# Inverting I-N by 32x32 blocks in a rotation loop that is unrolled twice

**Profiler page.** The page is one execution under the profiler, slowest core; times in us unless marked ns, Lnnn a source line. Parts: engine busy times, 40 slices in busy tenths (PEclk is TensorE's granted clock), DMA queues, the critical chain, the costliest instruction groups (busy, mean ns, idle before and its releaser), DMA issues. The chain is left out here.

```text
span 2503.2 us, 42482 instructions
## 1 busy us (share of the span) xinstructions
PE 2032.3 (81%) x13740; PEld 1343.2 (54%) x13740; DVE 1521.6 (61%) x3741; ACT 1129.9 (45%) x2930; POOL 882.0 (35%) x997
## 2 busy tenths in 40 slices
PE   2767888764588888888888699999995049999997
PEld 0222333321488888888887355555553026666665
DVE  5898888851688888888888355555554003444443
ACT  1645666673355555555555255555552012222221
POOL 1111111100677777777777000000000732333221
PEclk9889999988799999999999899999997569999998
DMA  2000000002300000000000111121110242222220
GB/s 84 23 21 25 27 28 28 26 31 111 130 0 0 0 0 0 0 0 0 0 0 0 42 50 50 52 58 56 52 42 25 77 149 72 78 85 85 73 69 7
DMA packets 69316, 103.87 MB, mean 41 GB/s; under 512 B 15560, under 2 KB 58253, under 8 KB 68439
## 3 DMA queue, kind: packets, MB, share of 16 engines
q1 hardware_dynamic: 48531, 71.97, 8.7%
q0 software_dynamic: 20672, 30.38, 4.3%
HBM read 57.48 MB, written 49.98 MB: 43 GB/s over the span
## 5 line engine op out<-in xcount | busy, mean ns | idle before, releaser
L957 ACT ACTIVATE st_F<-st_ps_s 125x512 f32<-125x512 f32 x400 | 206.6, 604 | 126.1 <-PE st_ps_s L895 126.1
L1248 ACT ACTIVATE at_F<-at_ps_s 128x500 f32<-128x500 f32 x400 | 202.7, 599 | 129.2 <-PE at_ps_s L1124 129.2
L301 ACT ACTIVATE PQ<-pq 128x256 f32<-128x256 f32 x552 | 202.2, 366 | 109.6 <-PE pq L239 46.6
L1618 PE MATMUL ex_y<-ex_w,ex_hT 128*128 128x256 f32 (+1 forms) x1024 | 227.5, 380 | 0.0
L243 PE MATMUL pss<-ST,PQ 128*128 128x128 f32 x1104 | 217.2, 284 | 0.0
L1608 PE MATMUL ex_h<-ex_XT,ex_w 128*128 128x465 f32 (+1 forms) x512 | 211.1, 573 | 1.7 <-DMA ex_w<-in_w 1.7
L1618 PEld LDWEIGHTS ex_y<-ex_w,ex_hT 128*128 128x128 f32 (+1 forms) x1024 | 187.4, 185 | 32.5 <-issue 3.2
L1694 DVE TENSOR_TENSOR ex_yo<-ex_y,ex_b 128x256 f32<-128x256 f32 x64 | 27.2, 424 | 265.2 <-PE ex_y L1618 264.3
L303 ACT ACTIVATE ST<-pss 128x128 f32<-128x128 f32 x644 | 177.4, 276 | 13.8 <-PE pss L243 7.8
L1090 POOL TENSOR_TENSOR at_xs<-at_xs,aw_bp 125x512 f32<-125x512 f32 x25 | 31.9, 1277 | 430.3 <-DMA at_xs<-in_x 430.3
L237 PE MATMUL pq<-PQ 128*128 128x128 f32 x920 | 177.7, 275 | 0.0
(11 more groups left out here) (352 smaller groups left out, 4950.4 us busy)
## 6 DMA issues: line engine op xcount, KB each, us to landing
ex_w<-in_w SPq DMA_DIRECT2D x16, 1024.0 KB, 9.6
write_rows<-st_big SPq DMA_DIRECT2D x1, 7812.5 KB
ex_xr<-expert_rows SPq DMA_DIRECT2D x8, 903.0 KB
st_xs<-in_x POOLq DMA_DIRECT2D x50, 125.0 KB, 2.4
xT_tiles<-st_XK POOLq DMA_DIRECT2D x50, 125.0 KB, 2.4
at_xT<-xT_tiles SPq DMA_DIRECT2D x25, 250.0 KB
at_xs<-in_x SPq DMA_DIRECT2D x25, 250.0 KB
x_rows<-x SPq DMA_DIRECT2D x25, 250.0 KB
```

The source lines that it names most:

```text
L301: a.activation(PQ[x][(k + 1) % 2][:, 0:w, :].rearrange("p a b -> p (a b)"), pq[x][:, 0:w * P], ACT.Copy).then_inc(s_p[x], 1)
L957: a.activation(F[g][h][0:T, :], S[h][0:T, :], ACT.Square).then_inc(a_sq, 1)
L1248: a.activation(F[n % 2][h][:, :, :].rearrange("p g t -> p (g t)"), S[h][:, 0:2 * TW], ACT.Square).then_inc(a_sq, 1)
L1618: last = pe.matmul(p_y[n % 2][0:m, 0:C], hT[:, f, j * P:j * P + m], w2s[:, b, f, :], start=(f == 0), stop=(f == FC - 1))
```

**Old kernel.**

| | before |
|---|---|
| time, median of 3 runs | 2505.92 us (2505.61 to 2509.63) |
| profiled execution | 2504.91 us |
| its span | 2503.2 us |
| rotation loop, from the first to the last start of a transposition that begins a turn's inverse | 652.6 to 1372.1 us |
| turns of the loop | 46 (644 copies into ST, 14 per turn) |
| granted TensorE clock, mean of the span | 0.938 |

**Task.**

```python
def step(mat, t):
    i, j, theta = t
    c = jnp.cos(theta); s = jnp.sin(theta)
    ri = mat[i]; rj = mat[j]
    mat = mat.at[i].set(c * ri - s * rj)
    mat = mat.at[j].set(s * ri + c * rj)
    return (mat, None)
mat, _ = jax.lax.scan(step, jnp.eye(256), (src, dst, edge_weight))
return x @ mat.T
```

**Patch.** The products of the inverse are made on the four diagonal 32x32 blocks of N alone, with weights and outputs of 32 partitions each: a block of size 32 needs five levels, steps 1 to 4 squaring both N and its transpose (`out`) and both partial inverses (`acc`, kept in PSUM). Steps 5 to 8 join the four inverses to two of 64x64, and these to one of 128x128. All results of a step and block are copied to SBUF by one instruction of ScalarE, ten per block and turn. GpSimd's diagonal matrix and the product with ones become two transpositions of a broadcast column; GpSimd's copies of the parameters and its two one-hot matrices FT go away, and VectorE makes one one-hot `own` per block that serves both R and `chain_d`; the mask moves to a column of V that ScalarE multiplies in as a scale. I+N is no longer formed. The loop body stands twice, with `par`, `nxt`, `N`, `own` and `V` doubled, so that turns come in pairs. The core of the diff (old functions as shown above):

```diff
+    def body(i, b):
+        fetched(i + 2)
         g.wait_ge(s_setup, i * 2 + 2); g.sem_inc(s_go, 1)
-        g.tensor_copy(cur[:, :, :], nxt[:, :, :]).then_inc(s_cur, 1)
-        g.wait_ge(s_pard, i + 2); g.sem_inc(s_go, 1)
-        g.tensor_copy(parn[:, :, :], pard[:, :, :]).then_inc(s_par, 1)
-        g.wait_ge(s_cur, i + 1)
-        g.wait_ge(s_par, i + 2)
-        g.wait_ge(s_zr, i + 1); g.sem_inc(s_go, 1)
-        for x in X2:
-            g.tensor_scalar(zd[:, x, :], ident[:, :], parn[:, x, Z:Z + 1], None, ALU.mult).then_inc(s_zd, 1)
-        fetched(i + 2)
         g.wait_ge(s_wts, i + 1); g.sem_inc(s_go, 1)
         for x in X2:
-            g.tensor_scalar(r1[:, :], rowk[:, :], cur[:, x, 0:1], cur[:, x, 2:3], ALU.is_equal, ALU.mult).then_inc(s_gc, 1)
-            g.tensor_scalar(r2[:, :], rowk[:, :], cur[:, x, 1:2], cur[:, x, 3:4], ALU.is_equal, ALU.mult).then_inc(s_gc, 1)
-            g.wait_ge(s_gc, i * 4 + 2 * x + 2); g.sem_inc(s_go, 1)
+            g.tensor_scalar(r2[:, :], rowk[:, :], nxt[b][:, x, 1:2], nxt[b][:, x, 3:4], ALU.is_equal, ALU.mult).then_inc(s_gc, 1)
+            g.wait_ge(s_own, i * 2 + (x + 1)); g.sem_inc(s_go, 1)
+            g.tensor_scalar(r1[:, :], own[b][x][:, :], nxt[b][:, x, 4:5], None, ALU.mult).then_inc(s_gc, 1)
+            g.wait_ge(s_gc, i * 4 + (2 * x + 2)); g.sem_inc(s_go, 1)
             g.tensor_tensor(RR[x][:, :], r1[:, :], r2[:, :], ALU.add).then_inc(s_R, 1)
-            g.wait_ge(s_R, i * 2 + x + 1); g.sem_inc(s_go, 1)
-        for x in X2:
-
-            g.wait_ge(s_dl, i * 2 + (x + 1)); g.sem_inc(s_go, 1)
-            g.tensor_scalar(FT[x][:, :], row1[:, :], cur[:, x, 4:5], None, ALU.is_equal).then_inc(s_FT, 1)
-        g.wait_ge(s_FT, i * 2 + 4); g.sem_inc(s_go, 1)
-
-def chain_v(pe, x, i):
-
-    i2 = i * 2
-    pe.wait_ge(s_m, i2 + (x + 1))
-    pe.wait_ge(s_wts, i + 1)
-    pe.matmul(pv[:, 0:D], WT[:, x, 0, :], M[:, 0, :], start=True, stop=False)
-    pe.matmul(pv[:, 0:D], WT[:, x, 1, :], M[:, 1, :], start=False, stop=True).then_inc(s_v, 1)
-
-def chain_d(pe, x, i):
-
-    i2 = i * 2
-    pe.wait_ge(s_vs, i2 + (x + 1))
-    pe.wait_ge(s_FT, i2 + (x + 1))
-    for r in range(2):
-        last = pe.matmul(pd[r][:, 0:D + 1], FT[x][:, r * P:(r + 1) * P], V[:, :], start=True, stop=True)
-    last.then_inc(s_dl, 1)
+            g.wait_ge(s_R, i * 2 + (x + 2)); g.sem_inc(s_go, 1)
+    turns(g, body)
...
+    def put(out, lhsT, rhs, start=True):
+        return pe.matmul(out, lhsT, rhs, start=start, stop=True, skip_group_check=True)
+    def zrow(i, b, zx_done=None, vs_done=None):
+        pe.wait_ge(s_par, i + 1)
+        if zx_done is not None:
+            pe.wait_ge(s_zx, zx_done)
+            pe.wait_ge(s_vs, vs_done)
+        for x in X2:
+            last = pe.transpose(pv[:, D + x * P:D + (x + 1) * P], par[b][:, x, Z:Z + 1].to_broadcast([P, P]), ident[:, :])
+        last.then_inc(s_zr, 1)
+    def n_turned(x, i, b, kept_before=None):
+        pe.wait_ge(s_setup, i * 2 + (x + 1))
+        if kept_before is not None:
+            pe.wait_ge(s_ak[x], kept_before)
+        pe.transpose(pc[x][:, CNT:CNT + P], NN[b][x][:, :], ident[:, :]).then_inc(s_pe[x], 1)
+    def begun(x, i, b):
+        n, nt, out, acc = NN[b][x], NT[x], pc[x], pa[x]
+        pe.wait_ge(s_ak[x], i * STEPS + 1)
+        pe.sem_inc(s_pgo, 1)
+        for k in range(4):
+            r = blk(k)
+            put(out[r, 0:Q], nt[r, r], n[r, r])
+            put(out[r, Q:2 * Q], n[r, r], nt[r, r])
+            put(acc[r, 0:2 * Q], ident[r, r], eye2[r, :, :].rearrange("p o q -> p (o q)"))
+            put(acc[r, 0:Q], ident[r, r], nt[r, r], start=False)
+            last = put(acc[r, Q:2 * Q], ident[r, r], n[r, r], start=False)
+        last.then_inc(s_pe[x], 1)
+    def level(x, i, k):
+        q, out, acc = CQ[x], pc[x], pa[x]
+        pe.wait_ge(s_ak[x], i * STEPS + (k + 1))
+        pe.sem_inc(s_pgo, 1)
+        for m in range(4):
+            r = blk(m)
+            if k < 4:
+                put(out[r, 0:Q], q[r, 1, :], q[r, 0, :])
+                put(out[r, Q:2 * Q], q[r, 0, :], q[r, 1, :])
+                put(acc[r, 0:Q], q[r, 0, :], q[r, 2, :], start=False)
+                last = put(acc[r, Q:2 * Q], q[r, 1, :], q[r, 3, :], start=False)
+                continue
+            u = slice(CUT + m * Q, CUT + (m + 1) * Q)
+            put(out[r, u], ident[r, r], q[r, 2, :])
+            last = put(out[r, u], q[r, 0, :], q[r, 2, :], start=False)
+            if m < 3:
+                t = slice(CUT + P + (m % 2) * Q, CUT + P + (m % 2 + 1) * Q)
+                put(out[r, t], ident[r, r], q[r, 3, :])
+                last = put(out[r, t], q[r, 1, :], q[r, 3, :], start=False)
+        last.then_inc(s_pe[x], 1)
+    def joined(x, i, b, k):
+        n, nt, u, out = NN[b][x], NT[x], UT[x], pc[x]
+        t0 = P
+        pe.wait_ge(s_ak[x], i * STEPS + (k + 1))
+        pe.sem_inc(s_pgo, 1)
+        if k == 5:
+            for m in (0, 2):
+                put(out[blk(m), CXY:CXY + Q], n[blk(m + 1), blk(m)], u[blk(m + 1), blk(m + 1)])
+            last = put(out[blk(1), CXY:CXY + Q], nt[blk(0), blk(1)], u[blk(0), t0:t0 + Q])
+        elif k == 6:
+            for m in (0, 2):
+                put(out[blk(m), CUT + (m + 1) * Q:CUT + (m + 2) * Q], u[blk(m), t0:t0 + Q], XY[x][blk(m), 0:Q])
+            last = put(out[blk(1), CUT + P:CUT + P + Q], u[blk(1), blk(1)], XY[x][blk(1), 0:Q])
+        elif k == 7:
+            last = put(out[0:HALF, CXY:CXY + HALF], n[HALF:P, 0:HALF], u[HALF:P, HALF:P])
+        else:
+            last = put(out[0:HALF, CUT + HALF:CUT + P], u[0:HALF, t0:t0 + HALF], XY[x][0:HALF, :])
+        last.then_inc(s_pe[x], 1)
...
+    def chain_d(x, i, b):
+        pe.wait_ge(s_vs, i * 2 + (x + 2))
+        for r in range(2):
+            last = pe.matmul(pd[r][:, 0:D + 1], own[1 - b][x][:, r * P:(r + 1) * P], V[1 - b][x][:, :], start=True, stop=True)
+        last.then_inc(s_dl, 1)
...
+    def body(i, b):
+        for x in X2:
+            begun(x, i, b)
+        zrow(i + 1, 1 - b, i + 1, i * 2 + 1)
+        chain_v(0, i, b)
+        for k in (1, 2):
             for x in X2:
+                level(x, i, k)
+        chain_d(0, i, b)
+        for k in (3, 4):
+            for x in X2:
+                level(x, i, k)
         for x in X2:
+            joined(x, i, b, 5)
+        pe.wait_ge(s_zx, i + 2)
+        chain_v(1, i, b)
+        for k in (6, 7):
+            for x in X2:
+                joined(x, i, b, k)
+        chain_d(1, i, b)
         for x in X2:
+            joined(x, i, b, 8)
+        for x in X2:
+            n_turned(x, i + 1, 1 - b, (i + 1) * STEPS)
+        for x in X2:
+            pe.wait_ge(s_R, i * 2 + (x + 2))
             for r in range(2):
+                last = pe.matmul(pw[:, x * D + r * P:x * D + (r + 1) * P], RR[x][:, r * P:(r + 1) * P], UT[x][:, 0:P], start=True, stop=True)
         last.then_inc(s_wt, 1)
+    done = turns(pe, body)
...
+    def v_kept(x, i, b):
+        a.wait_ge(s_v, i * 2 + (x + 1))
+        a.activation(V[1 - b][x][:, 0:D], pv[:, 0:D], ACT.Copy, scale=V[1 - b][x][:, D:D + 1]).then_inc(s_vs, 1)
 
     def zrow_kept():
         a.activation(zx[:, :, :].rearrange("p a b -> p (a b)"), pv[:, D:2 * D], ACT.Copy).then_inc(s_zx, 1)
 
+    def kept(x, i, k):
+        a.wait_ge(s_pe[x], i * STEPS + (k + 1))
+        p = pc[x]
+        if k == 0:
+            out, src = NT[x][:, :], p[:, CNT:CNT + P]
+        elif k < 5:
+            out, src = CQ[x][:, :, :].rearrange("p (o f) q -> p o (f q)", o=2), pca[x][:, :, 0:2 * Q]
+        elif k in (5, 7):
+            out, src = UT[x][:, :], p[:, CUT:CUT + P + HALF]
+        elif k == 6:
+            out, src = XY[x][:, 0:Q], p[:, CXY:CXY + Q]
+        elif k == 8:
+            out, src = XY[x][0:HALF, :], p[0:HALF, CXY:CXY + HALF]
+        else:
+            out, src = UT[x][0:HALF, HALF:P], p[0:HALF, CUT + HALF:CUT + P]
+        a.activation(out, src, ACT.Copy).then_inc(s_ak[x], 1)
...
+    def body(i, b):
+        for x in X2:
+            kept(x, i, 1)
+        v_kept(0, i, b)
+        a.wait_ge(s_zr, i + 2)
+        a.wait_ge(s_setup, i * 2 + 2)
+        zrow_kept()
+        for k in range(2, 7):
             for x in X2:
+                kept(x, i, k)
+        v_kept(1, i, b)
+        for k in range(7, 10):
+            for x in X2:
+                kept(x, i, k)
         for x in X2:
+            kept(x, i + 1, 0)
         a.wait_ge(s_wt, i + 1)
         a.wait_ge(s_v, i * 2 + 2)
         a.activation(WT[:, :, :, :].rearrange("p x a b -> p (x a b)"), pw[:, :], ACT.Copy).then_inc(s_wts, 1)
+    done = turns(a, body)
...
+    def found(x, i, b):
+        base = i * 8 + 4 * x
+        zrow, p, n = zx[:, x, :], par[b], nxt[b]
         for k, q in enumerate((Z, QO, QL)):
+            last = v.scalar_tensor_tensor(q3[:, k, :], zrow, p[:, x, q:q + 1], zrow, ALU.is_lt, ALU.mult)
         last.then_inc(s_dc, 1)
+        v.wait_ge(s_dc, base + 1)
```

(206 more changed lines are left out.)

89 lines of the change are left out of this document (18 added, 71 removed).

**Outcome.** Run time went up by 11.6%.

The changed kernel takes 2797.86 us (median of 4 runs, 2789.96 to 2808.49) against 2506.78 us before: ratio 1.116, 95% interval 1.112 to 1.120. It is 291 us slower; 2446 us were forecast, in a range that ended at 2540 us.

What follows compares the result with a forecast made beforehand. VectorE's ring was taken to bound the loop, with the inverse just under it: 14.7 us a turn, less some of up to 0.9 us relief, taken as 14.3; 1.3 us less over 46 turns, 60 us, gives 2446 us, range 2390 to 2540.

Steps and rivals of the forecast that it cites:

- the ring of VectorE: In the loop, waits through m_update(1), chain_v(0), two ScalarE copies and VectorE set the turn: 14.3 us, 1.3 less.
- the relief: VectorE's second comparison, 802 against 344 ns for the same shape, gets faster through GpSimd's lighter work: up to 0.9 us per turn.
- The inverse must fit under that.: TensorE's ten steps of the tiled inverse, at 10 ns a small record, take 12 to 13 us, just under VectorE.
- blocks that are also cut to 32 rows do not overlap so: Rival, TensorE's small products: 30 ns a record, ten dependent steps about 18.5 us, 2640 us in all; slower had 0.24.

**Why the prediction was wrong.**

**Main cause.** The tiled products, in the order in which they stood, took TensorE's clock down. The changed kernel's loop ran at a granted clock of 0.66 on average against 1.00 before, and a turn took 21.91 us against 15.61. With four wide products per turn added (128x128 by 128x256, of constants that nobody reads) and the small ones left in their order, the clock was 0.98 and the time 2638.76 us, 159 us less than the 2797.86 us of the change, although the added work costs about 2.5 us a turn. (Four small products per block were joined to one in that run, which I count as 0.3 us a turn; that alone does not bring 159 us.) A turn of the changed kernel at the full clock is an estimate of 16.5 us, from a turn of another run with eight wide products added (21.55 us at a clock of 1.00, less eight times 0.63 us). So of the 284 us that 45 turns lost, about (16.5 - 15.61) x 45 = 40 us are the price of the small products at the full clock, less what the rest of the change gained, and about (21.91 - 16.5) x 45 = 243 us are the clock. By the run with four wide products a turn at the full clock would be 15.8 us, and the clock's share 275 us.

**What set it off: the order of the small products.** Products of one 32x32 tile stand four or five in a row. Records then start 20.8 ns apart on average at 2.4 GHz; going round the four tiles, 8.9 ns. With that order alone changed, and the same products, the kernel took 2509.91 us, within 0.2% of before, at a mean clock of 0.88: it gave back 288 of the 291 us, price and clock together. The clock fell in the same place in either order, behind a stretch of mostly small products, but in the better order it was back after about 7 us, while in the changed kernel most stretches at half lasted about 31. Why the order does that no run isolates. That TensorE waits at the end of that stretch cannot be all of it: in the better order it was busy for a smaller part of the loop (85% against 95%) and had the higher clock.

**Half right: the ring of VectorE.** The prediction took GpSimd out of the ring of waits that ends at VectorE, counted two sums against two one-hot rows and got 14.3 us a turn (14.7 without a relief of the comparisons by GpSimd's lighter work, 13.8 with all of it), and 2446 us. With everything of the change but the tiled inverse a turn was 14.90 us and the time 2478.03 us, 1.1% faster than before: 0.7 us a turn where 1.3 were forecast. The way did get shorter, with VectorE's wait for zx down from 2.46 to 1.7 us a turn. The term that was mis-sized is the relief: the second comparison fell from 802 to 398 ns there, 0.8 us a turn for both blocks, but the first rose from 344 to 486 ns and the other three from 366 to 432 ns, 0.7 us a turn, so nearly all of it was given back.

**Wrong: "The inverse must fit under that."** This is the step that failed. The prediction priced a small record at 10 ns from products of an earlier stage and put a level of one block at 0.33 us and all of TensorE's steps at 12 to 13 us, just under VectorE. But the price was read from a place where only two products stood in a row on a tile; here 32 records at 20.8 ns are 0.67 us a level at the full clock, and at 31.4 ns 1.00 us at the lower one. TensorE became the engine that sets the turn, with about 16.5 us at the full clock and 21.91 us as it ran. The 10 ns was right for the other order. So a spacing was carried over without the order of the tiles that had produced it, and without the clock.

**Missing: the clock.** The prediction took the clock of before, 1.00 in the loop, as given, and put nothing in its sum for a loss of it: this is the larger part of the miss. Its rival, "blocks that are also cut to 32 rows do not overlap so", named 30 ns a record, 18.5 us for TensorE's steps and 2640 us; the kind of failure was right, but the mean spacing was 20.8 ns at the full clock, and 31.4 ns only where the clock was at half. At half the clock the wide products on the path take nearly twice as long too: the four records of `chain_d` took 2.08 us at 1.2 GHz and 1.13 us at 2.4. So the time went 158 us past even that case.

The Trainium skill, page "TensorE: Matmul & The Clock Gate", section "What's actually happening", names the two levels of 1.2 and 2.4 GHz; the trace agrees, with stretches at 0.50 and at 1.00 and none between that lasted. The same page of the Trainium skill, section "The mechanism", says that a weight load overlaps running products only when its row group differs; the trace points the same way, with 8.9 ns between neighbours on different tiles against a mean of 20.8 where four stand on one, but no run shows that the weight load is what keeps them apart. The Trainium skill, same page, section "Wait — 56ns, not 53.3ns?", says that starts are never closer than about 25 ns however small a product is; the traces do not agree for neighbours on different tiles, with 8.9 ns, and the measurement decides.

**What to carry to other kernels.**

If you cut a product into tiles, let neighbours in the program lie on different tiles, with the loop over tiles innermost: here that was worth 288 us. It is no promise of a gain: in the better order the tiled inverse took 2509.91 us, and the old inverse of 128x128 products with the rest of the change 2478.03 us. Before you price TensorE work at a measured rate, ask whether the new work will keep the clock that the rate was measured at: look at the granted clock of each stretch first, since an engine that is busy for 95% of the time can still run at half its clock. And price a product from rows with the same neighbours, not only the same shape.

**What the runs showed that I had not expected.**

More work made the kernel faster: four wide products per turn that nobody reads took 159 us off the change's 2797.86 us, with the clock at 0.98 instead of 0.66. Whether they help in the better order of the small products was not tried.

The unrolled loop body seems close to a limit of length. Sixteen wide products more in it (eight a turn) raised the instructions moved from 1.46 to 4.55 MB and put a stop of about 4 us at the head of each pass, with the clock at half behind it; eight wide products in exchange for twelve small ones did not (1.29 MB). The Trainium skill, page "Runtime: NRT & Kernel Launch", section "Instruction fetch mechanics", says that a taken branch whose target is no longer in the fetched window has to wait for a DMA fetch. That agrees with the 134 kB per pass, which I worked out from the page of the profile; no run here varied the length alone, so the limit is not shown.

The better order still leaves the loop uneven: turns of 13.36 us (clock 0.97) mostly alternate with turns of 17.14 us (0.83), 15.35 us on average over the loop. VectorE is busy for 9.46 us in the short one and 14.52 in the long one, so a short turn does not hold a whole turn's work of VectorE, and 13.4 us is no forecast for all of them. What a clock of 1.00 throughout would bring was not tried.
